# An attention layer with a gate: orders from a walk in time, and TensorE's work in quarters of 32 columns

**Profile.** The page is one execution under the profiler, slowest core; times in us unless marked ns, Lnnn a source line. Parts: engine busy times, 40 slices in busy tenths (PEclk is TensorE's granted clock), DMA queues, the critical chain, the costliest instruction groups (busy, mean ns, idle before and its releaser), DMA issues.

```text
span 581.7 us, 9555 instructions; the slowest of 8 cores (575.6 to 581.7 us)
## 1 busy us (share of the span) xinstructions
PE 519.4 (89%) x2688; PEld 207.9 (36%) x2688; DVE 222.9 (38%) x335; ACT 398.0 (68%) x495; POOL 122.1 (21%) x157
## 2 busy tenths in 40 slices
PE   2889989889979898899999999999998998999896
PEld 1334433333324343333333333433342333333242
DVE  4447566455311230452022212113110635545625
ACT  2256667767655876787688887677748887888650
POOL 0433332221110211011011111010100332252215
PEclk9989999999989999999999999999999999999899
DMA  7933244043111110111010103110205222223113
GB/s 167 282 105 103 91 145 146 19 154 119 37 37 36 38 55 0 55 38 36 1 38 1 42 32 107 39 37 37 74 0 163 72 91 75 91 73 109 61 50 146
DMA packets 17488, 43.68 MB, mean 75 GB/s; under 512 B 2336, under 2 KB 2336, under 8 KB 17056
## 3 DMA queue, kind: packets, MB, share of 16 engines
q1 hardware_dynamic: 17440, 43.07, 23.7%
HBM read 34.67 MB, written 8.39 MB: 74 GB/s over the span
## 4 chain that ended last, share of the span: by engine, by line
PE 62%; ACT 14%; issue 11%; DVE 8%; DMA 3%; POOL 1%; ACTq 0%; SPq 0%; DVEq 0%; POOLq 0%
PE PSF L556 34%; PE PSS L568 10%; PE PSO L586 10%; ACT PT L732 9%; PE PSO L588 7%; DVE QA L696 2%; DVE QA L695 2%; DMA xfirst<-x 2%; DMA wo_sb<-wo 1%; ACT Rb L742 1%; ACT Rb L741 1%; ACT Rb L744 1%; DVE Vp L638 1%; DVE QA L655 1%; PE PSS L556 1%
## 5 line engine op out<-in xcount | busy, mean ns | idle before, releaser
L732 ACT ACTIVATE PT<-PSS,neg 128x1024 f16<-128x1024 f32 (+1 forms) x320 | 299.3, 982 | 110.0 <-PE PSS L568 106.7
L761 POOL TENSOR_TENSOR PT<-PT,tri_sb 128x256 f16<-128x256 f16 x128 | 88.2, 699 | 424.8 <-ACT PT L732 421.0
L556 PE MATMUL PSF<-XG,wqk 128*128 128x512 f16 x512 | 126.2, 383 | 3.9 <-DVE Vp L638 2.2
L586 PE MATMUL PSO<-PT,Vp 128*128 128x512 f16 (+1 forms) x320 | 111.5, 353 | 11.2 <-DVE QA L696 8.9
L568 PE MATMUL PSS<-QA,KT 64*128 64x512 f16 (+3 forms) x640 | 99.4, 353 | 24.4 <-ACT PT L732 17.7
L588 PE MATMUL PSO<-PT,Vp 128*128 128x512 f16 (+1 forms) x320 | 108.9, 350 | 0.0
L556 PEld LDWEIGHTS PSF<-XG,wqk 128*128 128x128 f16 x512 | 49.0, 98 | 58.6 <-issue 7.0
L638 DVE TENSOR_TENSOR Vp<-PSF,bvb 128x512 f16<-128x512 f32 x32 | 22.1, 691 | 117.7 <-PE PSF L556 117.6
L556 PE MATMUL PSF<-wv_sb,XG 128*128 128x512 f16 x256 | 65.9, 384 | 1.1 <-DVE Vp L638 0.7
L568 PEld LDWEIGHTS PSS<-QA,KT 64*128 64x128 f16 x640 | 27.3, 93 | 109.2 <-issue 107.9
L649 DVE TENSOR_SCALAR KT<-PSF,bqk 128x512 f16<-128x512 f32 x32 | 24.0, 750 | 92.4 <-PE PSF L556 92.1
(11 more groups left out here) (39 smaller groups left out, 268.4 us busy)
## 6 DMA issues: line engine op xcount, KB each, us to landing
wqk<-wqk SPq DMA_DIRECT2D x32, 512.0 KB, 3.4
xin<-x SPq DMA_DIRECT2D x24, 256.0 KB, 3.2
out<-esb SPq DMA_DIRECT2D x24, 256.0 KB, 2.0
wbuf<-wT SPq DMA_DIRECT2D x16, 256.0 KB, 3.3
wv_sb<-wv SPq DMA_DIRECT2D x2, 1024.0 KB, 12.3
wo_sb<-wo SPq DMA_DIRECT2D x1, 2048.0 KB, 8.7
out<-elast SPq DMA_DIRECT2D x8, 256.0 KB, 2.4
xfirst<-x SPq DMA_DIRECT2D x4, 256.0 KB, 4.8
```

The costliest lines, as they stand in the source:

```text
L556: ins = pe.matmul(ps(n), l, r, start=ec == 0, stop=ec == ECH - 1)
L586: pe.matmul(PSO[:, 0, off:512], Vp[:, sc, p, 0:128], PT[u % 6][:, 0, off:512], start=first, stop=last)
L732: act.activation(PT[u % 6][:, :, off:512], PSS[:, 2 * t[2]:2 * t[2] + 2, off:512], AF.Exp, bias=neg2[:], scale=0.125).then_inc(s_exp, 1)
L761: pool.tensor_tensor(a, a, tri2, ALU.mult).then_inc(s_mask, 1)
```

**Old kernel.**

| what | value |
|---|---|
| time, median of 3 runs | 583.13 us (581.75 to 584.07) |
| the profiled execution, slowest core: its span | 581.7 us (all cores 575.6 to 581.7) |
| TensorE matmuls (PE) | 519.4 us busy (89%), 2,688 instructions |
| weight loads (PEld) | 207.9 us (36%) |
| VectorE (DVE) | 222.9 us (38%) |
| ScalarE (ACT) | 398.0 us (68%), 299.3 us of it exponentials |
| GpSimd (POOL) | 122.1 us (21%) |
| granted TensorE clock, mean | 0.991 on the slowest core |
| chain that ended last | PE 62%, ACT 14%, issue 11%, DVE 8%, DMA 3% |
| ScalarE's logarithms and exponential of the inverse | 18.8 + 19.0 + 20.2 us |
| ScalarE's table loads in the gate bursts | 10 of 1,283 ns |

**Computes.**

```python
x = L0_attn_hidden_states                      # (8, 2048, 1024) f16
xn = _layernorm(x, axis=-1)
# attention: 16 heads of 64, causal
q = shape_heads((hidden_states @ wq.T + bq) * scaling)
k = shape_heads(hidden_states @ wk.T + bk)
v = shape_heads(hidden_states @ wv.T + bv)
scores = jnp.einsum('bhtd,bhsd->bhts', q, k)
mask = jnp.triu(jnp.full((T, T), -10000.0, dtype=jnp.float32), k=1)
attn = jax.nn.softmax(scores.astype(jnp.float32) + mask, axis=-1).astype(jnp.float16)
out = jnp.einsum('bhts,bhsd->bhtd', attn, v)
s = out.transpose(0, 2, 1, 3).reshape(B, T, E) @ wo.T + bo
# gate
result = jnp.einsum('bsd,od->bso', x, weight)  # x is xn here
pooled = x.reshape(*x.shape[:-1], x.shape[-1] // r, r).sum(axis=-2)
g = _silu(result + pooled @ disha)
x = x + s * g
```

**Change tried.** The program is written anew. The orders of the five engines no longer come from quotas but from the class Plan: it walks through time with a duration for each piece of work, and lets each engine take the next ready piece by rank. TensorE's choice is scores when a batch is due, then values, then chunks of the tiles in a fixed list. The banks of the tiles are chosen in the walk.

Every product chunk of 128 columns is now four matmuls of 32 columns, into four quarters of the partitions. The values are four such quarters per key block, with no ones beside them; the sums are made apart, with 32 columns of ones, in a bank of their own (PSR), where for tc > 0 the two key blocks of a batch go to different quarters. VectorE inverts the sums: a transpose by blocks of 32, a sum of the two parts, a reciprocal of 16 columns, a transpose back, and one multiplication of 128 partitions. The gate is made with a tanh (weights halved, gate = (tanh + 1) * half), whose table is the same as that of the exponential. The first four token tiles are transposed on TensorE, the other twelve by the DMA queue. Their 1/std comes from GpSimd. For the output, GpSimd makes bias * gate + x ahead, and VectorE multiplies and adds. 28 small matmuls run before the first transpose. Exponentials have four slots of a batch each; before it was six of a key block.

```diff
+def tile_order():
+
+    v = {(c, h): [("V", t, h) for t in range(4 * c, 4 * c + 4)] for c in range(NTC) for h in range(2)}
+    g = [("G", t, h) for t in range(NTT) for h in range(2)]
+    o = [("O", t, h) for t in range(NTT) for h in range(2)]
+    out = v[0, 0] + kq(0, 0)
+    out += kq(0, 1, 2, 3) + v[0, 1] + kq(0, 4, 5, 6, 7) + v[1, 0] + kq(1, 0, 1)
+    out += mix(kq(1, 2, 3) + v[1, 1] + kq(1, 4, 5, 6, 7), g[0:8]) + v[2, 0] + kq(2, 0, 1)
+    out += mix(kq(2, 2, 3) + v[2, 1] + kq(2, 4, 5, 6, 7), g[8:10]) + mix(g[10:26] + v[3, 0], g[26:32]) + kq(3, 0, 1)
+    out += kq(3, 2, 3) + v[3, 1] + kq(3, 4, 5, 6, 7) + o
+    return out
...
+PACE = {0: 14.0, 1: 9.0, 2: 7.0, 3: 5.0}
+class Plan:
...
+        b = self.next_s
+        if b < len(BS):
+            tc, p, units = BS[b]
+            after = [("EV", "K", tc, p), ("EV", "Q", tc, p)]
+            early = 0.0
+            if b:
+                after += [("E", u) for u, _, _ in BS[b - 1][2]]
+
+                if all(a in self.done for a in after):
+                    early = min(0.225, self.done[after[-1]] - self.done[after[-2]])
+            add(1 if self.chunks >= self.quota[b] else 4, "S", b, after, 0.1 - early)
+        b = self.next_pv
+        if b < len(BS):
+            tc, p, units = BS[b]
+            after = [("MASK" if sc >= 4 * tc else "E", u) for u, sc, _ in units]
+            after += [("EV", "V", sc, p // 4) for _, sc, _ in units]
+            if b == FIRST[tc, p] and 8 * tc + p:
+                after.append(("N4", 8 * tc + p - 1))
+            add(2, "PV", b, after, 0.2)
+        for n, ec in self.open:
+            add(3, "MM", n, self.tile_needs(self.tiles[n], ec), 0.1)
+        if self.next_tile < len(self.tiles):
+            n = self.next_tile
+            t = self.tiles[n]
+            banks = range(6) if self.next_s == len(BS) else range(2)
+            for k in banks:
+                if k not in taken:
+                    after = self.tile_needs(t, 0)
+                    if self.held[k] is not None:
+                        after.append(self.held[k])
+                    if k >= 2:
+                        after.append(("E", len(UNITS) - 1))
+                    if t[0] == "G" and t[1] < 13 and t[1] > 0:
+                        c = (t[1] - 1) // 4
+                        after += [x for x in kq(c, *range(8))] + [("V", t[1] - 1, h) for h in range(2)]
+                    add(3.5 + k * 0.01, "NEW", (n, k), after, 0.1)
...
+    def walk(self):
+        while True:
+            choices = self.pe_choices()
+            starts = {}
+            if choices:
+                first = min(c[0] for c in choices)
+                starts["PE"] = first
+            for e in ("ACT", "DVE", "POOL", "SP"):
+                got = self.pick(e)
+                if got:
+                    starts[e] = got
+            if not starts:
+                break
+            engine = min(starts, key=lambda e: starts[e] if e == "PE" else starts[e][0])
+            if engine == "PE":
+                c = min((c for c in choices if c[0] <= first + 0.01), key=lambda c: c[1])
+                self.pe_run(c[0], c[2], c[3])
                 continue
+            start, at = starts[engine]
+            _, _, token, us, _ = self.waiting[engine].pop(at)
+            self.order[engine].append(token)
+            self.free[engine] = start + us
+            if engine == "SP":
+                mb = self.sizes[token[0]]
+                begin = max(start + us, self.dma_free)
+                self.dma_free = begin + mb / 0.22
+                self.done[token] = self.dma_free + 2.0
+            else:
+                self.done[token] = start + us
+        assert not any(self.waiting.values()), {e: w[:3] for e, w in self.waiting.items()}
+        assert self.next_tile == len(self.tiles) and self.next_pv == len(BS) and not self.open
...
+                elif t[0] == "XT":
+                    tt = t[1]
+                    sp.wait_ge(s_xn, tt + 1)
+                    sp.dma_start_transpose(out=XG[:, tt + 1, :, :], in_=xn[tt % 2][:]).then_inc(s_xt[tt % 4], 16)
...
-                        ins = pe.matmul(ps(n), l, r, start=ec == 0, stop=ec == ECH - 1)
+                    for q in range(4):
+                        ins = pe.matmul(ps(n)[QW * q:QW * q + QW, :], l[:, QW * q:QW * q + QW], r, start=ec == 0, stop=ec == ECH - 1)
...
-                        pe.matmul(PSO[:, 0, off:512], Vp[:, sc, p, 0:128], PT[u % 6][:, 0, off:512],
-                                  start=first, stop=last)
-                        pe.matmul(PSO[:, 1, off:512], Vp[:, sc, p, 64:192], PT[u % 6][:, 1, off:512],
-                                  start=first, stop=last).then_inc(s_pv, 1)
+                        for q in range(4):
+                            c = p * NP + QW * q
+                            pe.matmul(PSO[QW * q:QW * q + QW, off:512], V[:, sc, c:c + QW], PT[:, slot, i, q // 2, off:512],
+                                      start=head and i == 0, stop=tail and i == 1)
+                    for h in range(2):
+                        for i, (u, sc, off) in enumerate(units):
+
+                            q = 2 * h + (i if tc else 0)
+                            ins = pe.matmul(PSR[QW * q:QW * q + QW, off:512], ones[:], PT[:, slot, i, h, off:512],
+                                            start=head and (i == 0 or tc > 0), stop=tail and (i == 1 or tc > 0))
+                    ins.then_inc(s_pv, 1)
...
+                elif t[0] == "GM":
+                    _, tt, h = t
+                    n = TILES.index(("G", tt, h))
+                    dve.wait_ge(s_th, n_th[tt, h])
+                    if tt in (13, 14):
+                        dve.wait_ge(s_xt[(tt + 1) % 4 if tt == 13 else 3], 48)
+                    dve.scalar_tensor_tensor(gate(tt, h), th[by_th.index((tt, h)) % 2][:], 1.0, ps(n),
+                                             ALU.add, ALU.mult).then_inc(s_gm, 1)
...
+                elif t[0] == "N1":
+                    k = t[1]
+                    dve.wait_ge(s_pv, LAST[k // 8, k % 8] + 1)
+                    if k > 0:
+                        dve.wait_ge(s_n2b, k)
+                    dve.transpose(T1[:], PSR[:]).then_inc(s_n1, 1)
+                elif t[0] == "N2":
+                    k = t[1]
+
+                    part = lambda q: T1[QW * q:QW * q + QW, :].rearrange("p (j c) -> p j c", c=QW)[:, :, 0]
+                    dve.wait_ge(s_n1, k + 1)
+                    if k > 0:
+                        dve.wait_ge(s_n2c, k)
+                    if k < 8:
...
+                    dve.reciprocal(R16[:], S16[:]).then_inc(s_n2c, 1)
...
+                    wide = R16.ap()
+                    wide = bass.AP(wide.tensor, wide.offset, [list(wide.ap[0]), [1, 16], [0, QW]])
+                    dve.transpose(R[:].rearrange("p (j c) -> p j c", c=QW), wide).then_inc(s_n3, 1)
+                elif t[0] == "N4":
+                    k = t[1]
+                    dve.wait_ge(s_n3, k + 1)
+                    dve.tensor_tensor(QA[k // 8][:, k % 8, :], PSO[:], R[:], ALU.mult).then_inc(s_nrm, 1)
...
-                elif t[0] == "LNK":
-                    k = t[1]
-                    tc, p = k // 8, k % 8
-                    act.wait_ge(s_pv, sum(8 * (4 * c + 4) for c in range(tc)) + (p + 1) * (4 * tc + 4))
-                    if k >= 2:
-                        act.wait_ge(s_nrm, k - 1)
-                    R = Rb[k % 2]
-                    act.activation(R[0:64, :], PSO[64:128, 0, :], AF.Ln)
-                    act.activation(R[64:128, :], PSO[0:64, 1, :], AF.Ln).then_inc(s_lnl, 1)
-                    act.wait_ge(s_lnl, k + 1)
-                    act.activation(R[:], R[:], AF.Exp, scale=-1.0).then_inc(s_rb, 1)
...
+                elif t[0] == "TH":
+                    _, tt, h = t
+                    n = TILES.index(("G", tt, h))
+                    i = by_th.index((tt, h))
+                    act.wait_ge(s_tile, n_tile["G", tt, h])
+                    if i >= 2:
+                        act.wait_ge(s_gm, i - 1)
+                    act.activation(th[i % 2][:], ps(n), AF.Tanh).then_inc(s_th, 1)
```

More of the change, by code:

```diff
@@ L31, in batches @@
     return out
[L34 to L60, removed]
@@ L64 @@
[L64 to L91, removed]
-                continue
[L94 to L247, removed]
-                units = bs[b][2]
-                order.extend([("S", b), ("E", b, 0)])
-                advance(sum(512 - off for _, _, off in units) / 2400 + 0.2)
-                lag.append(b)
-                end = None
-                if len(lag) > 2:
-                    c, r, old = bs[lag[0]]
-                    for u, sc, _ in old:
-                        emitted += needed(q, [("V", sc, r // 4)])
-                    end = values(lag.pop(0))
-                order.append(("E", b, 1))
-                if tc == 3 and (p, i) in ((3, 3), (4, 0), (4, 5), (5, 2), (5, 6), (6, 3), (6, 6), (7, 3)):
-                    order.append(("XB",) + xb.pop(0))
-                if end in GATES:
```

(199 more changed lines are left out.)

611 lines of the change are left out of this document (356 added, 255 removed).

**Estimate beforehand.** The prediction took TensorE to bound the kernel, busy 519.4 of 581.7 us. Its sum was 583 - 26 (values and sums) - 8 (transposes) - 8 (ScalarE) = 541 us, 8 times in 10 between 519 and 576 us.

**Outcome.** Faster: a run takes 7.3% less time than it did.

| | before | after |
|---|---|---|
| time, median | 582.98 us | 540.98 us |
| ratio, 95% interval | 1 | 0.9272 (0.9254 to 0.9289) |
| span of the profiled execution, slowest core | 581.7 us | 538.6 us |
| TensorE matmuls busy; rest of the span | 519.4; 62.3 us | 486.8; 51.8 us |
| ScalarE busy | 398.0 us | 294.4 us |

The kernel is 42 us faster. Two of the five executions of the new kernel ran slower, at 559 us, with a lower granted clock on one or both dies; the ratio compares the others. Of the 43.1 us by which the span fell, 32.6 us are busy time of TensorE and 10.5 us are time in which it stood. The new busy time holds 3.0 us of the 28 small matmuls that were added at the start.

The account below looks back on a forecast made before the run.

Parts of the forecast that it names:

- ScalarE's relief: ScalarE loses the logarithm, the inverse's exponential (about 58 us) and ten table loads; some 8 of 17.7 us of scores' waiting return.
- Narrow sums: Values and sums on TensorE: column quarters stream side by side, a batch costs less, 120 chunk-widths go, 26 us saved.
- Transposes by DMA: Twelve token transposes leave TensorE for the DMA queue, at 0.66 us each: 8 us saved.
- late DMA transposes: Token transposes by DMA could come late and add a few us in the first quarter; no separate chance given.
- The other side: quarters too dear: Product chunks in quarters cost 0.245, not 0.214 us: 40 us, values and sums 13 more, about 594 us; slower overall 0.15.
- Seams stay: TensorE between product chunks and scores: scores still change the tiling, so seams of about 0.1 us remain.
- The end of a pair: Four VectorE operations still precede the next values after each pair; the 8.9 us of waiting there stays.

**Why the prediction was right.**

**The main cause.** The new kernel took 540.98 us where the one before took 582.98, above all because TensorE, busy 89% of the span before, has less to do: with the softmax's sums made at full width again the kernel took 564.42 us (24 us more), with twelve token transposes back on TensorE 549.2 us (8 us more). The rest goes to ScalarE's relief. With all three undone in one kernel the time was 585.85 us, 1.0027 times that of the kernel before, so these three parts take back the whole gain (44 us). The forecast of 541 us named these three and no other, with 26, 8 and 8 us.

**Narrow sums, 26 us forecast.** The forecast was that 120 of 544 chunk-widths of 512 columns would go. With the sums at four quarters per key block in place of two, and the orders untouched, the kernel took 564.42 us, 24 us more. The step was right: TensorE bounds the kernel, quarters of 32 columns in different column groups stream side by side (four in 0.22 us), and a batch of two full key blocks costs three widths where it cost four.

**Transposes by DMA, 8 us forecast.** With them on TensorE, which was then busy 8.5 us longer, the kernel took 549.2 us, 8 us more. The fear of late DMA transposes did not come true: none is waited for.

**ScalarE's relief, 8 us forecast: this term was mis-sized.** With ScalarE's load put back alone (the bias of the exponentials from a tile, and five idle copies at the end of each pair in place of the logarithms and the exponential) the kernel took 567.33 us, 26 us more. Counted last, after the two TensorE parts, it is still 44 - 24 - 8 = 12 us; this is an estimate that takes the two as adding up, and no run undid just those two. Three things were missed. The forecast counted logarithms, exponentials of the inverse and table loads, but not that a bias given as a constant shortens each of 320 exponentials from 1,110 to 1,022 ns; that edit alone made the kernel before 9.4 us faster (574.53 us), though taking it back in the new kernel cost only 1.3 us (542.93 us). It priced the relief by one row, 17.7 us of scores waiting for exponentials, as though the waits for the end of a pair had nothing to do with ScalarE; in the loaded kernel the output products waited 13.2 us for the multiplications that end a pair. And it had no term for the clock: 11 of the 28 us by which the span grew in the loaded kernel are the same matmuls taking longer, at a mean granted clock of 0.953 after 0.973. How much of the 26 us came from the five copies' place ahead of the next exponentials, how much from their length and how much from the orders written for them, was not separated.

**Why the sum still came out.** The term that was too small met costs that the forecast had left out. With all three parts undone, the rest of the change left the kernel at 585.85 us against 583.96 us for the kernel before on the same chip. A product chunk in quarters costs 0.218 instead of 0.214 us, an estimate of 1,280 x 0.004 = 5 us for the products. The output products wait 12.6 us for VectorE to empty their banks, a wait that the kernel before did not have. The granted clock is 0.973 in the mean after 0.991; over 538.6 us that is at most 14.5 us of lost speed against 5.2 us before. Against these stands a gain: with the three parts undone TensorE stood 33.5 us in the first 500 us, where it stood 52.4 us in the kernel before. After 500 us it stood 25 us against 10 us. Whether that gain is the walk's or that of another part was not measured. The total within 0.02 us of the forecast is therefore luck; the three causes are not.

**The other side: quarters too dear.** The forecast's strongest way to a slower kernel was that a quarter, with a weight load of its own, costs more than a quarter of a whole matmul. It was priced from the token transposes, a load and a 128-column matmul each 0.061 us, as 0.245 us a chunk and 594 us in all. The trace shows 0.218 us. The price was too high, since at the measured 0.214 us for 512 columns a matmul of 128 columns streams for 0.053 us by itself: the 0.061 us of a transpose say little about the loads.

**Seams stay: right, and half of the story.** The forecast kept the seam of 0.1 us around the scores, and did not ask why the products had been cut too. With the products whole and only values and sums in quarters, the kernel took 552.53 us, 11 us more: each change between the two forms costs another 0.10 to 0.11 us, and there were 153 more changes. Without cutting the products, a quarter of the change's gain is lost.

**The end of a pair: it did not stay.** The wait of the values for the inverse was forecast to stay at 8.9 us and is 4.5 us, of which one wait is 4.0 us. The forecast counted four operations on VectorE; the kernel issues nine (a transpose, four copies, an addition, a reciprocal, a transpose, a multiplication). What it did not see is that the inverse now also holds up VectorE's other work: the 12.6 us in which output products wait for their banks come after slow inverses, as that wait of 4.0 us does (last section).

**What to carry to other kernels.**

Column work removed from TensorE came back nearly one for one here (26 us by the widths, 24 us measured), where TensorE is busy 90% of the span; sums by ones need only 32 columns, if everything next to them is in quarters too, because each change of form costs 0.1 us. Give an activation's bias as a constant when it is one: it is a one-word edit, worth 9 us on the kernel before, whose ScalarE was thought off the path, and 1 us on the new one. Undo the parts of a large change together as well as one by one: alone they made 58 us, together 44, and only the joint run shows that everything else in the change, the new order included, summed to nothing. Then look where that sum comes from: here TensorE stood less for 500 us and more in the last 85.

**What the runs showed of the hardware that was not expected.**

**VectorE's small copies stretch beside GpSimd.** The inverse near the end of the span, timeline of the new kernel:

```profile
499.14 1.16 POOL L879 TENSOR_TENSOR xb<-xb,xin 128x512 f32<-128x512 f32 x1
499.52 3.21 DVE L781 COPY X<-T 32x16 f32<-32x16 f32 x4 [0.17 <-DVE T L767]
500.26 1.15 POOL L877 TENSOR_TENSOR xb<-bob,xn 128x512 f32<-128x512 f16 x1
...
502.66 1.15 POOL L877 TENSOR_TENSOR xb<-bob,xn 128x512 f32<-128x512 f16 x1
502.84 1.00 DVE L785 TENSOR_TENSOR S<-T,X 128x16 f32<-128x16 f32 x1
...
506.09 1.04 PE L666 MATMUL PSO<-PT,V 128*32 128x512 f16 x8 [4.05 <-DVE QA L801]
...
509.94 0.61 PE L666 MATMUL PSO<-PT,V 128*32 128x512 f16 x8
```

The same operations 22 us later, with no GpSimd operation beside most of them:

```profile
521.44 0.84 DVE L781 COPY X<-T 32x16 f32<-32x16 f32 x4 [0.17 <-DVE T L767]
522.39 0.18 DVE L785 TENSOR_TENSOR S<-T,X 128x16 f32<-128x16 f32 x1
```

Four copies of 16 columns take 3.21 us against 0.84, the addition 1.00 against 0.18 us. The timeline of this core lists 21 such groups of four copies. The 15 that run before 400 us, beside next to no GpSimd operation, take 0.70 to 0.71 us each. The five at 402, 428, 453, 477 and 500 us, with the f32 operations of GpSimd beside 96% or more of them, take 2.5 to 3.4 us. The last has GpSimd beside a third of it and takes 0.84 us. The reciprocal (0.25 us) and the two transposes (0.7 us) of the same inverses do not stretch.

The small operations seem to get on only between those of GpSimd. TensorE pays each time: after the five slow groups it waits 4.1, 4.0, 2.1 and 2.4 us for a bank of the output products, which VectorE empties late, and 4.0 us for the inverse itself, 16.7 us in all. The GpSimd operations are part of the change (bias * gate + x made ahead). No run took them away, so this is read from the trace only.

**The clock falls after TensorE's waits.** Windows of the new kernel (us, busy of PE, PEld, DVE, ACT, POOL, granted clock, DMA share, GB/s):

```profile
420.00:430.00 10.00, 10.00 (x172) 4.41 (x168) 6.03 (x8) 7.06 (x10) 8.54 (x9) 1.00 0.40 133
430.00:440.00 10.00, 5.98 (x62) 1.81 (x52) 8.38 (x12) 2.63 (x3) 6.15 (x6) 0.70 0.26 67
440.00:450.00 10.00, 10.00 (x154) 3.74 (x156) 2.76 (x4) 6.74 (x9) 4.75 (x6) 0.96 0.30 94
```

In the slice in which TensorE stands for 4 of 10 us, the mean granted clock is 0.70, so part of it ran at 1.2 instead of 2.4 GHz, and the next slice begins below full speed. In windows of 2 us, TensorE stands from 432 to nearly 436 us, the clock is 0.50 from 436 to 440 us, 0.79 in the next 2 us and 1.00 after that. After the wait of 4.05 us above, eight matmuls take 1.04 us at 506.09 and eight of the same form 0.61 us at 509.94. The other waits of 2.1 to 4.1 us after 400 us are followed by a clock of 0.50 to 0.53 too. Such a wait in this kernel thus costs more than its own length; its total cost was not separated.

**Four column quarters side by side cost nearly the same as one whole matmul:** 0.218 us for four matmuls of 128 x 32 on 512 columns against 0.214 us for one of 128 x 128.
